# Full attention with probabilities turned by VectorE in 32x32 blocks and values weighed in tiles of 32 rows

**Profile.** One profiled execution on the slowest core, in us unless ns is written; L12 is line 12 of the kernel. 1 busy time (PEld: TensorE's weight loads), 2 busy tenths in 40 slices (PEclk: granted clock), 3 DMA queues, 4 the chain that ended last, 5 costly groups with the idle time before them and its releaser, 6 DMA issues. The chain is left out here.

```text
span 2990.2 us, 98166 instructions
## 1 busy us (share of the span) xinstructions
PE 2707.9 (91%) x42036; PEld 2203.1 (74%) x42132; DVE 2222.5 (74%) x2917; ACT 1984.3 (66%) x3541; POOL 1323.9 (44%) x790
## 2 busy tenths in 40 slices
PE   5479989998999899899999986999999999997998
PEld 2257777777877787777778874777777777775887
DVE  5378888888888888888888884777877787784112
ACT  3357777777777777777777774666666676663443
POOL 0187887788778788877787860000000000000000
PEclk8689999999999999999999997999999999997999
DMA  0124333433334234334333330000000000000000
GB/s 31 57 65 97 89 81 75 98 85 82 92 85 108 69 87 101 82 72 99 87 80 89 75 83 13 4 6 8 5 9 6 4 9 6 8 2 15 15 21 28
DMA packets 204885, 159.04 MB, mean 53 GB/s; under 512 B 113448, under 2 KB 146224, under 8 KB 204336
## 3 DMA queue, kind: packets, MB, share of 16 engines
q1 hardware_dynamic: 204464, 152.92, 21.0%
HBM read 29.10 MB, written 1.05 MB: 10 GB/s over the span
## 5 line engine op out<-in xcount | busy, mean ns | idle before, releaser
L728 POOL TENSOR_TENSOR lt_t_sin<-lt_qk,lt_tab 128x512 f32<-128x512 f32 x384 | 685.5, 1806 | 308.3 <-DVE lt_qk L1084 304.6
L733 POOL TENSOR_TENSOR lt_qr<-lt_qr,lt_t_sin 128x1024 f32<-128x1024 f32 x192 | 454.9, 2369 | 29.3 <-POOL lt_t_sin L728 2.6
L1670 POOL MEMSET ex_ones<- 128x128 f32 x1 | 0.2, 204 | 944.8 <-POOLq L190 944.8
L1532 DVE TENSOR_REDUCE fa_neg_max<-bank 128x1 f32<-128x1024 f32 x256 | 301.5, 1220 | 114.9 <-PE bank L1373 114.9
L1459 ACT COPY fa_prob_t<-bank 128x512 f32<-128x512 f32 x384 | 211.3, 587 | 250.3 <-PE bank L1392 250.2
L786 PE MATMUL bank<-lt_w_high,lt_x_high 128*128 128x512 f32 x576 | 284.6, 494 | 75.2 <-POOL lt_w_low L696 51.5
L1466 ACT ACTIVATE fa_prob<-bank,fa_neg_max 128x1024 f32<-128x1024 f32 x256 | 285.2, 1114 | 17.6 <-DVE fa_neg_max L1532 7.3
L1076 DVE TENSOR_REDUCE lt_ssq<-lt_sq 128x32 f32<-128x2048 f32 x96 | 219.1, 2283 | 80.4 <-ACT lt_sq L960 80.2
L974 ACT COPY lt_v_tok<-bank 128x512 f32<-128x512 f32 x192 | 112.6, 586 | 226.6 <-PE bank L788 226.6
L803 PE MATMUL bank<-ident,lt_qr 128*128 128x128 f32 x1536 | 234.4, 276 | 29.7 <-POOL lt_qr L733 12.2
L1392 PEld LDWEIGHTS bank<-ident,fa_prob 128*128 128x128 f32 x2048 | 220.5, 141 | 51.6 <-issue 46.0
(11 more groups left out here) (226 smaller groups left out, 6134.9 us busy)
## 6 DMA issues: line engine op xcount, KB each, us to landing
lt_v<-lt_v_tok SPq DMA_DIRECT2D x576, 128.0 KB
lt_v<-lt_v_tok SPq DMA_DIRECT2D x192, 64.0 KB
lt_k_t<-lt_k_t SPq DMA_DIRECT2D x84, 128.0 KB, 2.7
lt_v<-lt_v SPq DMA_DIRECT2D x168, 64.0 KB, 2.0
lt_w_raw<-in_lt_wqkv_dram SPq DMA_DIRECT2D x36, 256.0 KB, 3.9
lt_x_s<-h_in SPq DMA_DIRECT2D x96, 64.0 KB, 3.0
lt_f_x<-h_mid SPq DMA_DIRECT2D x96, 64.0 KB, 2.2
ex_w<-in_ex_w_dram SPq DMA_DIRECT2D x18, 256.0 KB, 2.8
```

What stands on the lines that cost most here:

```text
L728: pool.tensor_tensor(dst[:, :, i, :], src[:, :, 1 - i, :], tab[:, g // 2 % 2, 1, at:at + 32].unsqueeze(1).to_broadcast([P, HEADS, 32]), AL ...
L733: pool.tensor_tensor(qr[:, g % 2, half], qr[:, g % 2, half], t_sin[:, :], ALU.add).then_inc(S.rotated, 1)
L1532: dve.tensor_reduce(neg_max[:, u % 2, par:par + 1], bank[:, 2 * par:2 * par + 2, :].rearrange("p a n -> p (a n)"), AX.X, ALU.max, negate=T ...
```

**Old kernel.**

| what | value |
|---|---|
| time, median of 3 runs | 2982.05 us (2981.36 to 2988.38) |
| the profiled execution's own time | 2992.16 us |
| its span | 2990.2 us |
| mean granted TensorE clock | 0.962 |
| TensorE matmul busy | 2707.9 us (91%) |
| VectorE busy | 2222.5 us (74%) |
| ScalarE busy | 1984.3 us (66%) |
| GpSimd busy | 1323.9 us (44%) |

**Task.**

```python
qkv = (x @ w_qkv.T).reshape(b, t, dh, 3, h).transpose(3, 0, 4, 1, 2)
q, k, v = qkv[0], qkv[1], qkv[2]
scores = jnp.einsum('bhid,bhjd->bhij', q, k) * dh ** -0.5
scores = scores + rel_bias_by_distance          # one number per distance i - j, constant beyond 127
attn = jax.nn.softmax(scores, axis=-1)
out = jnp.einsum('bhij,bhjd->bhid', attn, v)
out = out.transpose(0, 2, 1, 3).reshape(b, t, h * dh)
return out @ w_out.T
```

**Change tried.** In the full attention VectorE now turns the probabilities itself, in blocks of 32x32, straight from SBUF to SBUF; the sixteen transposes of TensorE, the copies out of PSUM and the division of the probabilities are gone. A block-wise turned unit holds 32 queries in each group of 32 partitions, so the values are weighed for four units (a quad) at a time, in matmuls whose weights are 32 rows x 64 columns of v and whose moving side is 32 rows x 4 units x 32 queries. Four row groups write to four banks, two heads to two column groups. The division comes after: GpSimd widens the inverses of the sums, VectorE turns them, eight small matmuls spread them over partitions, ScalarE copies them, and VectorE multiplies once for the quad. The value projections are placed in the order that this needs by 16 DMA transfers per half. The q and k projections are plain float32 matmuls of 256 columns instead of three passes over split operands, with the low parts made by GpSimd. The exponents of the second head are taken in two instructions, and each half of the score banks is waited for apart. The output projection goes through ScalarE (gate) and GpSimd (sum).

```diff
     PER = B * QB
     UNITS = PAIRS * PER
     HALVES = PAIRS * B
-    UPC = CH // P
-    CHUNKS = UNITS // UPC
-    JOBS = 6
+    UPQ = 4
+    QUADS = UNITS // UPQ
+    QPH = QB // UPQ
+    KB = N // 32
+    JW = 256
+    JPH = 12
...
+            return len(LOWS) * half + n
+        def jobs_at(u):
+            q, s = u // UPQ, u % UPQ
+            half = q // QPH + 1
+            if s % 2 == 1 or half >= HALVES:
+                return []
+            first = JPH * half + 6 * (q % QPH)
+            return list(range(first, first + 4) if s == 0 else range(first + 4, first + 6))
+        def outs_at(u):
+            q = u // UPQ - 2
+            return [2 * q, 2 * q + 1] if u % UPQ == 1 and 0 <= q < QUADS else []
+        def weighed_at(u):
...
+                def place_v(half):
+                    sp.wait_ge(S.v_tok, len(VALUES) * (half + 1))
+                    if half >= 2:
+                        sp.wait_ge(S.av, UPQ * QPH * (half - 1))
+                    blocks = v[:, half % 2, :, :].rearrange("p (t i) d -> p t i d", i=UPQ)
+                    for i in range(4):
+                        for a in range(4):
+                            sp.dma_start(blocks[32 * a:32 * a + 32, :, i, :], v_tok[32 * i:32 * i + 32, :, :])\
+                              .then_inc(S.v, 16)
...
+                def make_low(j):
+                    half, i = j // JPH, j % JPH
+                    kind, part = JOBS[i]
+                    cols = slice(JW * part, JW * part + JW)
+                    n = lows_done(half, LOWS.index(i))
+                    pool.wait_ge(S.high, n + 1)
+                    pool.tensor_tensor(qk_low[:, kind, half % 2, cols], raw[:, n % 4, :],
+                                       qk_high[:, kind, half % 2, cols].bitcast(F32), ALU.subtract).then_inc(S.low, 1)
+                def widen(q):
+                    pool.wait_ge(S.inv, q + 1)
+                    if q >= 1:
+                        pool.wait_ge(S.wide_t, q)
+                    pool.tensor_copy(inv_wide[:, :, :, :], inv_sum[:, :, :].unsqueeze(3).to_broadcast([P, 2, UPQ, 32]))\
...
-                    wait_free(pe, ("job", j))
-                    o = bank[:, turn_bank(("job", j)), :]
+                    if 4 <= j < JPH:
+                        wait_job_emptied(pe, j - 4)
...
-                        pe.wait_ge(s_h_low, 2 * b + part + 1)
+                        pe.wait_ge(S.w_scaled, half // 2 + 1)
+                    lo = PAD + part * JW
                     if kind < 2:
-                        c = 2 * b + part
-                        pe.matmul(o, w_high[:, kind, :], h_part(h_high, c), start=True, stop=False)
-                        pe.matmul(o, w_high[:, kind, :], h_part(h_low, c), start=False, stop=False)
...
-                def turn(u, i):
-                    use = ("prob", u, i)
-                    if i % 2 == 0:
-                        pe.wait_ge(s_scaled, 2 * u + i // 2 + 1)
-                    wait_free(pe, use)
-                    for j in range(4):
-                        at = 4 * (i % 2) + j
-                        mm = pe.transpose(bank[:, turn_bank(use), j * P:(j + 1) * P],
-                                          prob[:, u % 2, i // 2, at * P:(at + 1) * P], ident[:, :])
-                    mm.then_inc(s_turned, 1)
-                def weigh_v(u):
-                    half = u // QB
-                    at = u % UPC * P
-                    pe.wait_ge(s_turned_a, 3 * u + 3)
-                    pe.wait_ge(s_turned_v, u + 1)
-                    if u % QB == 0:
-                        pe.wait_ge(s_high, JOBS * (half + 1))
-                    if u >= UPC and u % 2 == 0:
-                        pe.wait_ge(s_att, u // 2 - 1)
-                    for kb in range(QB):
+                    mm.then_inc(S.scores, 1)
...
+                def weigh_v(q, s):
+                    half = q // QPH
+                    if s == 0:
+                        pe.wait_ge(S.turned, 2 * UPQ * (q + 1))
+                        if q % QPH == 0:
+                            pe.wait_ge(S.v, 256 * (half + 1))
+                    for kb in range(KB // UPQ * s, KB // UPQ * (s + 1)):
+                        for a in range(4):
+                            rows = slice(32 * a, 32 * a + 32)
+                            for par in range(2):
+                                d = slice(HD * par, HD * par + HD)
+                                mm = pe.matmul(bank[d, 4 + a, 0:P].rearrange("p (u r) -> p u r", u=UPQ),
+                                               v[rows, half % 2, kb, d],
+                                               prob_t[rows, q % 2, par, :, 32 * kb:32 * kb + 32],
+                                               start=kb == 0, stop=kb == KB - 1, skip_group_check=True)
+                    mm.then_inc(S.av, 1)
+                def spread_inverse(q):
+                    pe.wait_ge(S.wide_t, q + 1)
+                    if q == 0:
+                        pe.wait_ge(S.mean, 1)
+                    for a in range(4):
+                        rows = slice(32 * a, 32 * a + 32)
                         for par in range(2):
-                            mm = pe.matmul(bank[HD * par:HD * par + HD, AVB, at:at + P],
-                                           v[:, half % 2, kb, HD * par:HD * par + HD], prob_t[:, u % 2, par, kb, :],
-                                           start=kb == 0, stop=kb == QB - 1)
-                    mm.then_inc(s_av, 1)
...
+                    fresh = s == 0 or q is None
                     if u + 1 < UNITS:
                         scores(u + 1)
-                    if u < UNITS:
-                        for i in range(4):
-                            turn(u, i)
-                    if 1 <= u < UNITS + 1:
-                        weigh_v(u - 1)
-                    if job_at(u) is not None:
-                        job(job_at(u))
-                    if ("out", u // UPC - 1) in uses and u % UPC == 1:
-                        project_out(u // UPC - 1)
+                    wait_emptied(pe, u - 1)
+                    if s == 0:
+                        for j in jobs_at(u):
+                            job(j, fresh)
+                    if q is not None:
+                        weigh_v(q, s)
+                        if s == 2:
+                            spread_inverse(q)
+                    for n in outs_at(u):
+                        project_out(n, fresh)
+                    if s == 2:
+                        for j in jobs_at(u):
...
+                def round_job(j):
+                    half, i = j // JPH, j % JPH
+                    kind, part = JOBS[i]
+                    if i in LOWS:
+                        n = lows_done(half, LOWS.index(i))
+                        act.wait_ge(S.raw, n + 1)
+                        act.copy(qk_high[:, kind, half % 2, JW * part:JW * part + JW], raw[:, n % 4, :]).then_inc(S.high, 1)
+                def exponent(u):
+                    q = u // UPQ
+                    if u % UPQ == 0 and q >= 2:
+                        act.wait_ge(S.inv, q - 1)
+                    sums = row_sum[:, q % 2, u % UPQ, :]
+                    act.wait_ge(S.negmax, 2 * u + 1)
                     if u >= 2:
-                        act.wait_ge(s_av, u - 1)
-                    act.copy(prob_t[:, u % 2, i // 2, 4 * (i % 2):4 * (i % 2) + 4, :].rearrange("p k q -> p (k q)"),
-                             bank[:, turn_bank(("prob", u, i)), :]).then_inc(s_turned_a, 1)
-                def exponent(u, par):
-                    act.wait_ge(s_negmax, 2 * u + par + 1)
+                        act.wait_ge(S.turned, 2 * (u - 2) + 1)
+                    act.activation(prob[:, u % 2, 0, :], bank[:, 0:2, :].rearrange("p a n -> p (a n)"), ACT.Exp,
+                                   bias=neg_max[:, u % 2, 0:1], accum_out=sums[:, 0:1]).then_inc(S.probs, 1)
+                    act.wait_ge(S.negmax, 2 * u + 2)
                     if u >= 2:
-                        act.wait_ge(s_turned, 4 * (u - 2) + 2 * par + 2)
-                    act.activation(prob[:, u % 2, par, :], bank[:, 2 * par:2 * par + 2, :].rearrange("p a n -> p (a n)"),
-                                   ACT.Exp, bias=neg_max[:, u % 2, par:par + 1],
...
-                def empty_att(j):
...
+                def empty_inverse(q):
+                    if q >= 1:
+                        act.wait_ge(S.att, q)
+                    act.copy(inv_all[:, :, :], bank[:, 4:8, P:2 * P]).then_inc(S.inv_out, 1)
...
-                def scale_probs(u):
+                                          AX.X, ALU.max, negate=True).then_inc(S.negmax, 1)
...
+                def turn(u):
+                    q = u // UPQ
+                    if u % UPQ == 0 and q >= 2:
+                        dve.wait_ge(S.av, UPQ * (q - 1))
                     for par in range(2):
-                        r = inv_sum[:, u % 2, par:par + 1]
-                        dve.wait_ge(s_probs, 2 * u + par + 1)
-                        if u >= 2:
```

(234 more changed lines are left out.)

253 lines of the change are left out of this document (53 added, 200 removed).

**Forecast.** TensorE was taken to bound full attention before, one set of score banks after. Saving 0.9 us in each of 128 units (115 us), less 10 us of tail, gave 2982 - 105 = 2877 us; predicted 2880 us, between 2835 and 2945 us.

**Outcome.** New time over old: 0.9631, so faster.

| what | before | after |
|---|---|---|
| time, median of 4 runs | 2981.89 us (2981.36 to 2988.38) | 2872.95 us (2872.31 to 2875.35) |
| ratio, 95% interval | | 0.9631 (0.9615 to 0.9648) |
| span of the profiled execution | 2990.2 us | 2871.4 us |
| mean granted TensorE clock | 0.962 | 0.958 |

The kernel became 109 us faster; 2880 us had been predicted. The first view of the kernel after is the busy time by engine in full attention, as in the earlier trace rows.

The account below looks back on a forecast made before the run.

Parts of the forecast that it names:

- TensorE is the limit and stops being it: Full attention: TensorE, busy 834 of 835 us, loses transposes of 1.9 us per unit and then needs some 4.8 us.
- 128 matmul instructions on eight tiles take 2.0 us per unit: Weighing of the values: 128 instructions instead of 32, each on a quarter of the rows, take 2.0 us, as now (1.97).
- A block transpose of 1024 elements takes about 1.2 us: VectorE's turning of the probabilities: 1.2 us each, estimated from the maximum over as many elements, two per unit.
- The rival, 2.4 us each: Block transposes at half the assumed rate: VectorE needs 7.6 us per unit, about 3110 us in all; chance of slower 0.09.
- The loop through the score banks: Full attention: two maxima, the second head's exponents, half of the next scores and hand-overs take 5.2 us per unit.
- VectorE's own work the same: Full attention: maxima of 2.44 us, two block transposes and 0.3 us for inverses and product also make 5.2 us.
- ScalarE's emptying and rounding: First unit of a quad: up to 3 us of this besides 2.9 us of exponents pushes the unit over 6 us.
- 5.7 us per unit, 115 us saved, 10 us back in the tail: Full attention: mean unit 0.9 us shorter, times 128; the last quad's longer tail gives about 10 us back.

**Why the prediction was right, and which term of it was not.**

The main cause of the measured gain of 109 us (2981.89 to 2872.95 us, ratio 0.9631) is that TensorE, which was busy for 834 of 835 us in full attention, no longer makes the sixteen transposes of each unit, 1.9 us (a unit is 128 queries of one pair of heads; there are 128); the time that this leaves is then turned into shorter units by letting each half of the next scores start as soon as the exponents that read its banks are done. Four kernels show it:

| | scores wait for all exponents | each half waits for its own |
|---|---|---|
| probabilities turned by TensorE | 2981.89 us | 2982.54 us |
| turned by VectorE, weighed by quads | 2932.63 us | 2872.95 us |

Turning elsewhere is worth about 50 us by itself, the earlier start nothing by itself, and 60 us on top of the other. The lower row also has the plain query and key projections (in place of three passes over split operands) and the division behind the weighing; their shares weren't measured apart. The traces show that these projections aren't cheaper for TensorE: it was busy with them for 63 us of the stage before and for 70 us after. With the weighing it was busy for 252 and 279 us, and 18 us of spreading the inverses are new. So the transposes, 256 us, are the only large piece of work that TensorE lost. Cutting twelve of sixteen transposes out of the kernel before, with all its copies kept, gave 45 us (ratio 0.9847), which is most of that first step (in the traces the stage became 33 us shorter, against 44 us with the whole first step); TensorE then waited 41.9 us for the copies that free its banks and 22.7 us for exponents. Whether the earlier start needs the copies and the division gone to be worth its 60 us is not shown.

Point by point:

- *TensorE is the limit and stops being it.* Right. Its busy share of the stage fell from 100% to 90% (623.71 of 690 us), which is about 5.1 us per unit; 4.8 had been predicted. With the copies out of PSUM cut to a quarter and the transposes kept, the time stayed (ratio 0.9981, 0.9954 to 1.0008), so ScalarE's and VectorE's relief from copies was not the gain. The division's part is argued from the trace alone: before its transposes, which need the divided probabilities, TensorE was idle for 0.1 us in all.
- *128 matmul instructions on eight tiles take 2.0 us per unit.* Right: 128 in 2.10 us, against 1.97 us for 32 instructions on two tiles before. The Trainium skill, page "TensorEngine Tiling (Array Packing)", lists 32x64 as eight tiles in the section "Available Configurations", and its section "Key Properties" says that different tiles can work in parallel. The trace agrees: each instruction is shown with 276 ns, and one starts every 16 ns, against one every 62 ns on two tiles before.
- *A block transpose of 1024 elements takes about 1.2 us.* Right: 1217 ns, as long as the maximum over 1024 elements. The rival, 2.4 us each, did not come. The Trainium skill, page "Vector Engine (DVE) Microarchitecture Reference", section "3.8 The reshape front-end and per-opcode configuration", says that the 32x32 transpose is pipelined to one element per cycle per lane; the trace fits it: 1217 ns for 1024 elements per lane and 403 ns for 256 are 1.06 ns for each further element.
- *The loop through the score banks (two maxima, exponents of the second head, half of the next scores) sets 5.2 us, VectorE's own work the same.* The loop is right: five of eight units take 5.1 to 5.3 us. Where the scores waited for all exponents the kernel took 2932.63 us, 60 us more, and short units took 5.6 us. VectorE's 5.2 us is near too, since 42 of the 128 first maxima begin without a wait of over 0.15 us, but it is worth little: with half its transposes taken away from the third quad (four units) on, 145 us of work, the kernel gained only 10 to 15 us (2858.06 us).
- *ScalarE's emptying and rounding push the first unit of a quad over 6 us.* Wrong, and this is the step that failed. The stage has long units, but TensorE makes them. At the first unit of a quad it does four projections and a unit's share of the weighing in one go (2.05 + 2.10 us, behind a wait of 0.37 us for VectorE's product), so that the next scores begin 1.0 us after the exponents allow it. The bias matmuls of the last two of the eight units of a half (one pair of heads, one batch entry) come on top, 0.7 and 1.1 us. Those two units take 6.68 and 6.18 us, and one behind the query and key projections takes 5.73 us. ScalarE was idle for a third of the stage.
- *5.7 us per unit, 115 us saved, 10 us back in the tail.* Measured in the traces: 5.59 us, 126 us and 14 us. The mean came out so near partly by luck: the wrong reason for the long units had about the right size.

What stays open: when every weighing matmul was issued twice, the kernel took 3286.98 us instead of 2872.95 us. In the traces the stage, from its first maximum to the normalisation behind it, grew by 426 us (737.0 to 1163.4). The added matmuls explain 274 of these; 167 us more are gaps before weighing matmuls (187.4 against 20.0), nearly all without a releaser in the profile; the other matmuls took 21 us more, at a lower granted clock (0.96 against 0.99 from 1880 to 2570 us); and 35 us less were spent waiting ahead of the scores (11.4 against 46.5). So the double weighing shows that TensorE's load sets the time again, but not at what price per microsecond.

**What to carry to other kernels.**

Work that is taken from the engine that is always busy pays only until the next chain in line; look for that chain (here scores, maxima, exponents, scores, through one set of banks) and shorten it in the same change, since neither part alone gave half of the gain. A finer wait is worth nothing while the engine that waits has other work, and a lot once it hasn't. When work moves between engines, list per step what each does in one go: a mean load of 90% still had two units of eight lengthened by bunched projections, and two by bias matmuls.

**What the runs showed of the hardware that had not been expected.**

TensorE ran into gaps without a visible cause where it had very many short instructions. With 32 weighing matmuls per unit (the kernel before) there was no gap in them (0.0 us idle). With 128 per unit (the kernel after) there were 16 such gaps in 690 us, up to 1.86 us, 14.4 us in all. With 256 per unit (the same with every weighing matmul issued twice) there were 84 in the same stretch, up to 2.21 us, 107 us in all.

The gaps stand at fixed places in TensorE's instructions. Counted over the whole stage, from any gap to the next there are 127 or 128 matmuls or a multiple of that (within 4), in both kernels: 127, 256 or 637 for instance in the one, and 127, 128, 255 or 256 in nine of ten cases in the other. Each matmul has a weight load of its own, so 128 matmuls are 256 instructions. The DMA queue that carries instructions moved more each time, in the order before, after, weighed twice (queue and kind, packets, MB, share of 16 engines):

```profile
q8 instruction: 327, 5.36, 0.7%
```

```profile
q8 instruction: 411, 6.73, 1.0%
```

```profile
q8 instruction: 538, 8.81, 1.1%
```

From the second to the third, 127 packets came on top for 16,384 more matmuls and as many weight loads, or about 258 instructions per packet: one packet for one such place. That TensorE consumes its instructions faster than they arrive would explain this; no run tested it. It means that splitting a matmul into four on smaller tiles, free by its own time (2.10 against 1.97 us), isn't free without end.
